# Two-layer attention and clustering block: another interleaving of scores, small statistics and feature pieces

## The chip, the cores and the metric

The kernel runs on one core of a Trainium2 chip. The metric is the device time of one execution in microseconds (us), the median of the executions shown. Five engines work side by side: TensorE (PE in the rows; PEld is its weight loading), VectorE (DVE), ScalarE (ACT), GpSimd (POOL) and SyncE (SP), which issues all DMAs.

## The reference

Sixteen samples of 384 channels and 32 x 32 = 1024 positions, all float32, go through two residual layers.

```python
x = x + attention(group_norm(x))     # 12 heads of 32, softmax over 1024 keys, projection
x = x + clustering(group_norm(x))    # 8 heads of 48, folded into 4 quarters of 256 positions
```

`group_norm` has 32 groups of 12 channels. The clustering layer computes features f and values v, averages f and v over 4 x 4 cells of each quarter (16 centres), takes the cosine of each position's feature with each centre, keeps for each position only the centre with the largest sigmoid, gathers values by it, spreads them back, and projects.

## The kernel before, in words

**Windows and steps.** Layer 0 of one sample runs beside layer 1 of the sample before it. One such round is a window: `first` (no layer 1), 14 `full` windows (a loop of 7 iterations with two windows each), `last`, and `tail` (layer 1 only). A window with attention has 48 steps S, 16 for each of three groups of four heads. A step of the attention takes one block of 128 keys against 512 queries for four heads h: four score matmuls (`scores`, L654 to L661, into three rotating banks), four exponentials on ACT (`weights`, L822 to L828), two running sums of 1024 numbers on POOL (L1222), and the weighted values of the step before (`weighted_values`, L663 to L678, called PV here). Score h waits for the exponential three scores before it (L659).

**Items.** Everything else that PE computes into the four `work` banks is an item of a fixed list. `window_work` (L83) writes it per step: three maxima (`max`, the largest score of each query, computed ahead of time, L456), then the first other item, the fourth maximum, and the remaining items. `attention_work` (L48) and `layer1_work` (L70) say which items fall due in which step; `QK_AT` (L45), `NUM_AT` (L40) and `fixed` (L72) hold the steps. Item i waits until item i - 4 has been read out (L537 to L542), by DVE for the kinds in `VECTOR` (L36) and by ACT for those in `SCALAR` (L37). All engines walk the same list, each in order.

**The order inside a step.** On PE (L680 to L698) it is: score 0, score 1, item 0, score 2, item 1, score 3, item 2, PV, the rest; here S0 S1 M0 S2 M1 S3 M2 PV, since items 0 to 2 are maxima. ACT (L838 to L867) takes the exponentials and its items in the matching order, with extras (`scalar_extras`, L135) between them. DVE (L1137 to L1148) takes its items in order and does one extra (`vector_extras`, L112) behind each; POOL has extras too (`pool_extras`, L150).

**Items that the change touches.** `qk` is a 512-column piece of keys or queries for a later head group (`qk_chunk`, L459); ACT rounds it (L758), DVE subtracts the rounded part (L920). `hs1` and `hs2` (L578, L581) turn channel moments into group statistics and back for layer 1, `gs1` and `gs2` for layer 0. `cenT`, `vc`, `cn`, `cb` (L590 to L606) make the centres; `centres` on POOL (L1198) takes a power of `cn`, and `centre_row` on DVE (L1130) waits for it in step 17. `fa` and `fb` (L611 to L617) are the features of one quarter: `fa` two output pieces of 256 columns in one bank, `fb` the third in the next step. ACT reads each piece twice, as square (L782) and with its bias (L783). `num`, `agg`, `MT`, `outa`, `outb` follow.

**Small pieces on DVE.** `channel_moments` (L889) adds the squared mean to each channel's variance, in two tensor_tensor instructions over three numbers a partition (L895, L896), in steps 9 (layer 1) and 15 (layer 0). `group_variance` (L901) and `group_shift` (L905) work on one number a partition with scalar_tensor_tensor (L902, L906). `link` (L883) makes DVE wait for its own instruction; `CHAIN_FULL` (L108) counts the links of a full window. `least` (L276) holds 16 numbers a partition, one beside the other: the smallest exponent term of each position and head, to which L1077 adds one.

## Time and profile before

| | us |
|---|---|
| median of 3 runs (5323.16 to 5331.45) | 5323.18 |
| the profiled execution's own time | 5331.53 |
| its span, first to last instruction | 5329.7 |
| PE busy | 5004.7 (94%) |
| DVE / ACT / POOL busy | 3451.1 / 2384.5 / 3497.8 |
| mean granted TensorE clock | 0.960 of 2.4 GHz |

The profile records one execution. Times of the trace are from the span's start. Busy time is the time in which an engine has an instruction under way; matmuls overlap, so it isn't a measure of how much faster PE could be. A row of the timeline reads: start, duration in us, engine, line of the kernel, operation, tile written <- tiles read, shapes, count, and in brackets the idle time before it with what ended it. The granted clock is a share of 2.4 GHz.

### The profile page before, as it was taken

What the parts mean: (1) busy time and instruction counts of PE and PEld (TensorE: products, weight loads), DVE (VectorE), ACT (ScalarE), POOL (GpSimd) and SP (SyncE); (2) the same over time, 40 slices, a digit from 0 to 9 for tenths busy, and PEclk for the clock granted to TensorE, in tenths of its full rate; (3) what the DMA queues carried; (4) which work ended last, traced back from release to release, by engine and by line L of the source; (5) the groups of instructions that cost most, each with busy time, mean ns of one, the idle gap of its engine ahead of it and who ended that gap; (6) DMA issues with size and microseconds to landing.
All of it is one profiled execution on the core that took longest, in us unless ns stands there. A gap on an engine that the chain in (4) does not pass through costs nothing.

```text
span 5329.7 us, 84030 instructions
## 1 busy us (share of the span) xinstructions
PE 5004.7 (94%) x22265; PEld 2681.4 (50%) x22265; DVE 3451.1 (65%) x5863; ACT 2384.5 (45%) x4855; POOL 3497.8 (66%) x1556
## 2 busy tenths in 40 slices
PE   7899999999999999999999999999999999999987
PEld 3345545455454554545545455454555545555445
DVE  4766676666766667666666666766666576666753
ACT  2544444444444444444444444444444444444442
POOL 1886676666666666666767666666666676666671
PEclk8999999999999999999999999999999999999998
DMA  3221221212112121122111212112121211212100
GB/s 95 58 53 41 56 51 29 63 37 66 45 31 61 33 70 41 31 61 49 54 47 25 70 42 57 42 37 66 33 62 37 59 48 30 65 33 66 31 25 12
DMA packets 118530, 254.86 MB, mean 48 GB/s; under 512 B 35200, under 2 KB 39936, under 8 KB 118016
## 3 DMA queue, kind: packets, MB, share of 16 engines
q1 hardware_dynamic: 118016, 248.88, 18.0%
q8 instruction: 216, 3.54, 0.3%
q14 instruction: 298, 2.44, 0.1%
HBM read 71.01 MB, written 25.17 MB: 18 GB/s over the span
## 4 chain that ended last, share of the span: by engine, by line
PE 77%; DVE 9%; issue 7%; ACT 3%; SPq 1%; POOL 1%; DMA 1%; ACTq 0%; DVEq 0%; POOLq 0%
PE bank L675 13%; PE bank L660 12%; PE bank L456 11%; PE bank L463 9%; PE bank L469 5%; PE bank L588 5%; PE bank L610 4%; PE bank L616 4%; DVE mx L911 3%; PE bank L647 2%; PE bank L635 2%; PE bank L566 2%; ACT prob L827 2%; PE bank L629 1%; PE bank L651 1%
## 5 line engine op out<-in xcount | busy, mean ns | idle before, releaser
L1222 POOL TENSOR_TENSOR psums<-psums,prob 128x1024 f32<-128x1024 f32 x1152 | 2699.2, 2366 | 664.3 <-ACT prob L827 656.2
L911 DVE TENSOR_REDUCE mx<-bank 128x1 f32<-128x512 f32 x3072 | 1997.4, 677 | 812.8 <-PE bank L456 760.4
L827 ACT ACTIVATE prob<-bank 128x512 f32<-128x512 f32 x3072 | 1618.6, 605 | 733.7 <-PE bank L660 690.6
L456 PE MATMUL bank<-ks,qs 96*128 96x512 f32 x3072 | 1410.4, 461 | 74.9 <-DVE mx L911 67.7
L660 PE MATMUL bank<-qs,ks 98*128 98x512 f32 x3072 | 1310.4, 467 | 119.0 <-ACT prob L827 111.0
L1222 POOL TENSOR_TENSOR psums<-prob 128x1024 f32<-128x1024 f32 x192 | 453.7, 2383 | 998.8 <-PE bank L566 918.5
L675 PE MATMUL bank<-prob,vt 128*32 128x512 f32 x6144 | 873.2, 642 | 0.0
L660 PEld LDWEIGHTS bank<-qs,ks 98*128 98x128 f32 x3072 | 577.6, 193 | 568.1 <-ACT prob L827 377.0
L456 PEld LDWEIGHTS bank<-ks,qs 96*128 96x128 f32 x3072 | 601.1, 196 | 387.3 <-DVE mx L911 173.6
L463 PE MATMUL bank<-xn,wqkv 128*128 128x512 f32 x1152 | 550.3, 615 | 13.7 <-DVE mx L911 9.7
L463 PEld LDWEIGHTS bank<-xn,wqkv 128*128 128x128 f32 x1152 | 214.3, 195 | 327.0 <-issue 260.7
L1100 DVE RECIPROCAL rden<-rden 128x128 f32<-128x128 f32 x384 | 360.3, 939 | 18.4 <-ACT rden L765 17.5
L616 PE MATMUL bank<-xn,wf 128*128 128x256 f32 x1152 | 309.0, 418 | 14.1 <-DVE mx L911 11.7
L469 PE MATMUL bank<-wqkv,xn 128*128 128x256 f32 (+2 forms) x1488 | 316.0, 350 | 4.0 <-DVE qst L924 3.5
L469 PEld LDWEIGHTS bank<-wqkv,xn 128*128 128x128 f32 x1488 | 234.6, 194 | 158.0 <-DVE mx L911 88.6
L616 PEld LDWEIGHTS bank<-xn,wf 128*128 128x128 f32 x1152 | 232.5, 209 | 122.6 <-issue 62.4
L610 PE MATMUL bank<-wv,xn 128*128 128x384 f32 x768 | 275.4, 496 | 0.0
L675 PEld LDWEIGHTS bank<-prob,vt 128*32 128x32 f32 x6144 | 123.9, 110 | 294.0 <-ACT prob L827 244.4
L588 PE MATMUL bank<-ao,wproj 128*128 128x512 f32 x576 | 268.5, 603 | 0.1
L782 ACT ACTIVATE sqt<-bank,cols 128x256 f32<-128x256 f32 x192 | 91.0, 474 | 352.4 <-PE bank L616 352.4
L1206 POOL TENSOR_TENSOR rn<-nsq,cst 128x16 f32<-128x16 f32 x64 | 185.8, 2903 | 49.4 <-DVE nsq L1040 49.4
L924 DVE TENSOR_TENSOR qst<-bank,qst 128x512 fp32r<-128x512 f32 x96 | 66.4, 692 | 225.2 <-ACT qst L758 203.9
(117 smaller groups left out, 3910.5 us busy)
## 6 DMA issues: line engine op xcount, KB each, us to landing
ks<-kst SPq DMA_DIRECT2D x576, 128.0 KB, 2.3
qs<-qst SPq DMA_DIRECT2D x1152, 64.0 KB, 2.0
xc<-x SPq DMA_DIRECT2D x75, 512.0 KB, 3.6
xr<-x SPq DMA_DIRECT2D x51, 512.0 KB, 4.5
y<-xr SPq DMA_DIRECT2D x48, 512.0 KB, 3.5
qs<-nmp SPq DMA_DIRECT2D x192, 8.0 KB, 1.8
wqkv<-qkv_t SPq DMA_DIRECT2D x1, 1728.0 KB, 10.1
cst<-consts SPq DMA_DIRECT2D x1, 604.5 KB, 6.3
```

What stands on the lines that cost most here:

```text
L456: return mm(out, qs[0:96, half_buf, h, qt * P:qt * P + P], ks[0:96, buf, h, kh * 512:kh * 512 + 512], start=True, stop=True)
L463: last = mm(out[:, :], wqkv[:, k, w0 + g * P:w0 + g * P + P], xn[:, k, n0:n0 + 512], start=(k == 0), stop=(k == KC - 1))
L469: last = mm(out[:, 0:c1 - c0], xn[:, k, t * P:t * P + P], wqkv[:, k, 2 * C + c0:2 * C + c1], start=(k == 0), stop=(k == KC - 1))
L588: last = mm(out[:, :], wproj[:, k, oc * P:oc * P + P], ao[:, k, half * 512:half * 512 + 512], start=(k == 0), stop=(k == KC - 1))
L610: last = mm(out[:, 0:C], xn1[:, k, hf * P:hf * P + P], wv[:, k, :], start=(k == 0), stop=(k == KC - 1))
L616: last = mm(out[:, e * QT:e * QT + QT], wf[:, k, d * P:d * P + P], xn1[:, k, :], start=(k == 0), stop=(k == KC - 1))
L660: mm(score[(4 * S + h) % 3][:, :], ks[0:KROWS, win.ks(g), h, kb * P:kb * P + P], qs[0:KROWS, (2 * g + half) % 3, h, :], start=True, stop=T ...
L675: last = mm(obank[r, :], vt0[:, tkb, tg * P + 32 * h:tg * P + 32 * h + 32], prob[:, (2 * T + h // 2) % 6, (h % 2) * 512:(h % 2) * 512 + 51 ...
L827: nc.scalar.activation(prob[:, (2 * S + h // 2) % 6, (h % 2) * 512:(h % 2) * 512 + 512], score[(4 * S + h) % 3][:, :], ACT.Exp, scale=SCAL ...
L911: return v.tensor_reduce(mx[:, half, i, m % 2:m % 2 + 1], out[:, :], AX.X, ALU.max)
L1100: ins = v.reciprocal(r, r)
L1222: nc.gpsimd.tensor_tensor(psums[:, p, :], so_far, prob[:, (2 * S + p) % 6, :], ALU.add).then_inc(sum_done, 1)
```

## The change

The step's order becomes score 0, item 0, score 1, item 1, score 2, item 2, score 3, PV, the rest, and ACT follows it. `fa`, `fb` and `fc` are three items of 256 columns each, the first two in the step where `fa` was, the third where `fb` was; each k of `fa` waits only for its own part of xn1. `qk` pieces 1 and 2 of the first head group move one step earlier, `hs2`, `cenT` and `vc`, `cn` and the extras `pooled` (ACT) and `centres` (POOL) one step later. Three tensor_scalar instructions with per-partition scalars replace L895 and L896, and tensor_scalar replaces the two scalar_tensor_tensor of the group statistics. `least` gets a step of two numbers.

```diff
-SCALAR = (... "cenT", "fa", "fb", "v", "sT", "aT", "bT")
+SCALAR = (... "cenT", "fa", "fb", "fc", "v", "sT", "aT", "bT")
-QK_AT = {4: 3, 10: 0, 12: 1, 14: 2, 19: 3, 23: 0, 27: 1, 29: 2, 35: 3, 41: 0, 44: 1, 46: 2}
+QK_AT = {4: 3, 10: 0, 11: 1, 13: 2, 19: 3, 23: 0, 27: 1, 29: 2, 35: 3, 41: 0, 44: 1, 46: 2}
 def layer1_work(S):
-    fixed = {9: ("hs1 0",), 11: ("hs2 0",), 13: ("cenT 0", "vc 0"), 15: ("cn 0",), 18: ("cb 0",)}
+    fixed = {9: ("hs1 0",), 12: ("hs2 0",), 14: ("cenT 0", "vc 0"), 16: ("cn 0",), 18: ("cb 0",)}
-        out += [("fa", q)] * (S == n - 4) + [("fb", q)] * (S == n - 3) + [("nrm", q)] * (S == n - 2)
+        out += [("fa", q), ("fb", q)] * (S == n - 4) + [("fc", q)] * (S == n - 3) + [("nrm", q)] * (S == n - 2)
-CHAIN_FULL = 47
+CHAIN_FULL = 45
 def scalar_extras(kind):
-        at[12].append(("pooled", 0))
+        at[13].append(("pooled", 0))
 def pool_extras(kind):
-        at[15].append(("centres", 0))
+        at[16].append(("centres", 0))
-        least, share = (sb(name, [P, 16])[:, :] for name in ("least", "share"))
+        least, share = sb("least", [P, 16, 2])[:, :, 0], sb("share", [P, 16])[:, :]
 ...
-                    elif kind in ("fa", "fb"):
-                        if kind == "fa":
-                            pe.wait_ge(xn1_ready, win.count1(12, 3 * a + 3))
-                        for e, d in enumerate((0, 1) if kind == "fa" else (2,)):
-                            for k in range(KC):
-                                last = mm(out[:, e * QT:e * QT + QT], wf[:, k, d * P:d * P + P], xn1[:, k, :],
-                                          start=(k == 0), stop=(k == KC - 1))
+                    elif kind in ("fa", "fb", "fc"):
+                        d = ("fa", "fb", "fc").index(kind)
+                        for k in range(KC):
+                            if d == 0:
+                                pe.wait_ge(xn1_ready, win.count1(12, 3 * a + k + 1))
+                            last = mm(out[:, 0:QT], wf[:, k, d * P:d * P + P], xn1[:, k, :], start=(k == 0), stop=(k == KC - 1))
                     elif kind == "nrm":
-                        pe.wait_ge(freed_act, win.freed(win.number(("fb", a)))[1])
+                        pe.wait_ge(freed_act, win.freed(win.number(("fc", a)))[1])
 ...
                         scores(S, 0)
-                        scores(S, 1)
                     for kind, a in items[0:1]:
                         fill(S, kind, a)
                     if win.attends:
-                        scores(S, 2)
+                        scores(S, 1)
                     for kind, a in items[1:2]:
                         fill(S, kind, a)
                     if win.attends:
-                        scores(S, 3)
+                        scores(S, 2)
                     for kind, a in items[2:3]:
                         fill(S, kind, a)
+                    if win.attends:
+                        scores(S, 3)
 ...
-                link(v.tensor_tensor(msq[:, :], mv[:, :, 0], mv[:, :, 0], ALU.mult))
-                v.tensor_tensor(mv[:, :, 1], mv[:, :, 1], msq[:, :], ALU.add).then_inc(ready, 1)
+                for k in range(KC):
+                    last = v.tensor_scalar(mv[:, k, 1:2], mv[:, k, 0:1], mv[:, k, 0:1], mv[:, k, 1:2], ALU.mult, ALU.add)
+                last.then_inc(ready, 1)
 ...
-                link(v.scalar_tensor_tensor(out=g_var, in0=g_mean, scalar=g_mean, in1=g_sq, op0=ALU.mult, op1=ALU.subtract))
+                link(v.tensor_scalar(g_var, g_mean, g_mean, g_sq, ALU.mult, ALU.subtract))
 ...
-                v.scalar_tensor_tensor(out=g_shift, in0=g_mean, scalar=-1.0, in1=g_scale,
-                                       op0=ALU.mult, op1=ALU.mult).then_inc(ready, 1)
+                v.tensor_scalar(g_shift, g_mean, -1.0, g_scale, ALU.mult, ALU.mult).then_inc(ready, 1)
```

On ACT the order becomes exponential 0, item 0, exponential 1, extra 0, item 1, exponential 2, extra 1, item 2, exponential 3, and each feature piece is read by its own pair of conversions.

## Rows read from the trace of the kernel before

**Rows 1.** The page: busy us of each engine, share of the span, instructions.
```profile
PE 5004.7 (94%) x22265; PEld 2681.4 (50%) x22265; DVE 3451.1 (65%) x5863; ACT 2384.5 (45%) x4855; POOL 3497.8 (66%) x1556
```

**Rows 2.** Waits: engine, line, for whom; us in total, times, longest.
```profile
PEld bank L660 <- ACT prob L827: 377.0, 733, 5.5
...
PEld bank L456 <- DVE mx L911: 173.6, 214, 6.1
...
DVE mx L911 <- PE bank L456: 760.4, 537, 6.8
```

**Rows 3.** Timeline of step 8 of one full window.
```profile
2016.21 0.19 PEld L660 LDWEIGHTS bank<-qs,ks 98*128 98x128 f32 x1 [0.24 <-issue]
...
2016.68 0.19 PEld L660 LDWEIGHTS bank<-qs,ks 98*128 98x128 f32 x1
...
2016.80 2.06 ACT L827 ACTIVATE prob<-bank 128x512 f32<-128x512 f32 x4 [2.92 <-PE bank L660]
...
2017.45 0.19 PEld L660 LDWEIGHTS bank<-qs,ks 98*128 98x128 f32 x1 [0.35 <-ACT prob L827]
2017.56 0.19 PEld L456 LDWEIGHTS bank<-ks,qs 96*128 96x128 f32 x1
...
2018.10 0.16 PEld L675 LDWEIGHTS bank<-prob,vt 128*32 128x32 f32 x8 [0.36 <-ACT prob L827]
```

**Rows 4.** Timeline of steps 15 and 16 of the same window.
```profile
2066.19 4.67 POOL L1222 TENSOR_TENSOR psums<-psums,prob 128x1024 f32<-128x1024 f32 x2 [1.15 <-ACT prob L827]
...
2067.15 1.44 DVE L895 TENSOR_TENSOR msq<-mv 128x3 f32<-128x3 f32 x1
...
2068.62 2.27 DVE L896 TENSOR_TENSOR mv<-mv,msq 128x3 f32<-128x3 f32 x1
...
2071.54 0.29 PEld L456 LDWEIGHTS bank<-ks,qs 96*128 96x128 f32 x1 [3.31 <-DVE mx L911]
```

**Rows 5.** Stretches: steps 11, 12, sum of 9 to 12, the slow stretch.
```profile
core 0: us, PE busy (x) PEld busy (x) DVE busy (x) ACT busy (x) POOL busy (x), PEclk, DMA share, GB/s
...
2035.80:2042.50 6.70, 5.33 (x30) 3.06 (x28) 5.62 (x9) 2.94 (x6) 5.18 (x3) 1.00 0.25 79
2042.50:2049.90 7.40, 7.40 (x23) 2.93 (x23) 6.22 (x16) 3.15 (x7) 4.12 (x3) 0.77 0.13 24
sum 28.10, PE 25.69 PEld 11.80 DVE 25.16 ACT 11.15 POOL 18.63; mean PE 6.42 PEld 2.95 DVE 6.29 ACT 2.79 POOL 4.66
...
2071.50:2078.30 6.80, 6.76 (x19) 3.71 (x20) 3.14 (x6) 1.79 (x3) 1.64 (x1) 0.50 0.39 87
```

**Rows 6.** Single lines: duration min/median/max in ns, first and last start.
```profile
L903 DVE TENSOR_SCALAR gst<-gst x32: 145/146/146, 28.6 to 5224.3; 32x1 f32<-32x1 f32 x32
...
L902 DVE SCALAR_TENSOR_TENSOR gst<-gst x32: 209/854/1192, 28.4 to 5224.0; 32x1 f32<-32x1 f32 x32
...
L906 DVE SCALAR_TENSOR_TENSOR gst<-gst x32: 150/826/1803, 29.5 to 5225.1; 32x1 f32<-32x1 f32 x32
...
L1031 DVE SCALAR_TENSOR_TENSOR xr<-bank,cols,xr x96: 651/751/752, 351.0 to 5219.3; 128x512 f32<-128x512 f32 x96
...
L1077 DVE TENSOR_SCALAR least<-least x64: 164/992/8909, 479.7 to 5307.0; 128x16 f32<-128x16 f32 x64
```

**Rows 7.** Timeline: maxima of steps 10 and 19, their idle before.
```profile
2029.66 0.19 PEld L456 LDWEIGHTS bank<-ks,qs 96*128 96x128 f32 x1 [0.60 <-DVE mx L911]
...
2095.10 0.19 PEld L456 LDWEIGHTS bank<-ks,qs 96*128 96x128 f32 x1 [0.57 <-DVE bdc L1046]
```

**Rows 8.** Timeline of step 17: exponentials and the load of score 3.
```profile
2081.37 2.08 ACT L827 ACTIVATE prob<-bank 128x512 f32<-128x512 f32 x4
...
2082.04 0.19 PEld L660 LDWEIGHTS bank<-qs,ks 98*128 98x128 f32 x1 [1.17 <-ACT prob L827]
```

**Rows 9.** Timeline of step 22: load of `xc` and its normalization.
```profile
2113.76 0.45 SPq L419 DMA_DIRECT2D xc<-x  x1
...
2117.85 0.82 ACT L800 ACTIVATE xn<-xc,sc 128x512 f32<-128x512 f32 x1 [3.83 <-DMA xc<-x]
```

More of the change, by code:

```diff
@@ L36 @@
 VECTOR = ("max", "nm", "qk", "gs1", "gs2", "hs1", "hs2", "proj", "cn", "cb", "nrm", "num", "agg", "MT", "outa", "outb", "bw")
-SCALAR = ("den", "va", "vb", "v8", "vc", "cenT", "fa", "fb", "v", "sT", "aT", "bT")
+SCALAR = ("den", "va", "vb", "v8", "vc", "cenT", "fa", "fb", "fc", "v", "sT", "aT", "bT")
 MAX0, MAX1 = 5, 13
@@ L776, in take @@
                             ins = nc.scalar.activation(csqt[:, k, :], c, ACT.Square, bias=bf_c[:, k:k + 1])
-                    elif kind in ("fa", "fb"):
+                    elif kind in ("fa", "fb", "fc"):
                         if a and kind == "fa":
                             act.wait_ge(work_ready, win.ready(win.number(("num", a - 1))))
-                        for e, k in enumerate((0, 1) if kind == "fa" else (2,)):
-                            c = out[:, e * QT:e * QT + QT]
-                            nc.scalar.activation(sqt[:, k, :], c, ACT.Square, bias=bf_c[:, k:k + 1])
-                            ins = nc.scalar.activation(ft[:, k, :], c, ACT.Identity, bias=bf_c[:, k:k + 1])
+                        k = ("fa", "fb", "fc").index(kind)
+                        nc.scalar.activation(sqt[:, k, :], out[:, 0:QT], ACT.Square, bias=bf_c[:, k:k + 1])
+                        ins = nc.scalar.activation(ft[:, k, :], out[:, 0:QT], ACT.Identity, bias=bf_c[:, k:k + 1])
                     elif kind == "v":
@@ L842, in window @@
                         weights(S, 0)
-                        weights(S, 1)
                     else:
@@ L849, in window @@
                         take(S, kind, a)
+                    if win.attends:
+                        weights(S, 1)
                     for kind, a in waiting[0:1]:
                         extra(kind, a)
+                    for kind, a in items[1:2]:
+                        take(S, kind, a)
                     if win.attends:
                         weights(S, 2)
-                    for kind, a in items[1:2]:
-                        take(S, kind, a)
                     for kind, a in waiting[1:2]:
                         extra(kind, a)
+                    for kind, a in items[2:3]:
+                        take(S, kind, a)
                     if win.attends:
                         weights(S, 3)
-                    for kind, a in items[2:3]:
-                        take(S, kind, a)
                     if S % 8 == 0 and (S and win.attends or not S and win.second):
```

## The prediction

> **What bounds the kernel now.** I read the page first, then the waits, then one ordinary step of the timeline, then the places where steps are far longer than their work. TensorE (PE) is busy for 94% of the span [rows 1], so it is the resource, but the sum of its waits says where time can come from. The longest is the weight load of a score matmul waiting for a softmax exponential on ScalarE (ACT): 733 times in 768 steps, 377.0 us; the next is the maxima matmul waiting for VectorE (DVE), 173.6 us in 214 waits, while DVE itself idles 760.4 us for PE [rows 2]. So PE sets the time, in its own order, with one small hole in nearly every step and some large ones in a few steps.
>
> **The small hole.** Three score banks rotate, so the fourth score S3 needs the exponential of S0. In [rows 3] S0's matmul starts with the load of S1 at 2016.21; its exponential starts 0.59 later (2016.80), and S3's load comes at +1.24 after 0.35 idle. S3's matmul starts with the next load, at +1.35; M2 follows 0.23 later (2016.21 to 2016.68 is two issues of 0.23), and the first load of the weighted values (PV) stands at 2018.10, +1.89.
>
> **The large holes.** In step 15 two DVE instructions over 3 numbers a partition, L895 and L896, take 1.44 and 2.27 us, ending about when the two POOL additions (4.67 us from 2066.19) end; the maximum's matmul of step 16 then comes after 3.31 us of idle weight loader [rows 4]. Their shortest is 163 ns. Behind that hole the granted clock is 0.50 for 6.80 us, that is 1.2 instead of 2.4 GHz [rows 5]. L902 and L906 show the same stretching (0.21 to 1.19, 0.15 to 1.80 us), L903, a tensor_scalar on one number, never (145 to 146 ns in 32) [rows 6].
>
> **The change part by part**, against the profiled execution: span 5329.7, its own time 5331.5, which is 8.3 over the median of the runs, 5323.2. I subtract the sum from that median too. There are 16 windows of 48 attention steps; layer 1 works beside them in 15, and the moments and group statistics of layer 0, in steps 15 to 19, in 15 too.
>
> *Alternation.* The order becomes S0 M0 S1 M1 S2 M2 S3 PV. S3 stands six issues of 0.23 behind S0, +1.40, later than the +1.35 that the exponential allows; PV's load follows 0.32 behind, +1.72 instead of +1.89. Gain 0.17 a step. ACT loses nothing: its four exponentials take 2.06 in a row, 0.52 each, and scores now come every 0.47. Not every step can use it: in steps 9 to 12 DVE is busy for 25.16 of 28.10 us [rows 5], and 18, 19, 28, 29 carry long DVE pieces, 8 of 48. So 733 x 40/48 = 611 waits x 0.17 = **104 us**. Bounds: 0, if S3 stays as late, and 733 x 0.35 = 257, if the whole hole closed.
>
> *M0 ahead of S1.* Where M0 waits for DVE, S1 no longer goes ahead of it into the hole: 0.23 each. The 214 waits of a maximum are 13 a window over four maxima; I give M0 five: 5 x 16 x 0.23 = **18 us lost** (bounds 0 and 13 x 16 x 0.23 = 48). Queued behind M0 on PE are all four exponentials but one, and so POOL's first addition.
>
> *Moments.* Gone are L895, L896 and one link; three tensor_scalar with pointer scalars come. No row has such an instruction on one SBUF input. From below, L903 at 0.15; from above, L896 at 2.27 each. Nearest is L1031, which reads a pointer scalar and one SBUF tensor and never stretches (651 to 752 ns in 96, POOL or not) [rows 6]; I take 0.21, the least of L902, which has a pointer scalar. The hole 3.3 closes, the slow stretch gives back half of 6.8 = 3.4, less 0.5 for the new instructions: 6.2 x 15 windows = **93 us**.
>
> *Group statistics.* L902 and L906 become tensor_scalar: about 0.21 and 0.15. What they hold up is the maximum in steps 10 and 19, 0.60 and 0.57 idle [rows 7]; 0.5 each x 2 x 15 = **15 us**. Their bounds are 0 and 2 x 0.6 x 15 = 18.
>
> *Steps 11 to 16.* Key chunk 1 moves from step 12 to 11 and query chunk 2 from 14 to 13; hs2, pooled, cenT with vc, cn and centres go one step later. Matmuls, conversions and DMAs are as many. Step 11 and 12 show PE at 5.33 of 6.70 us and, in step 12, a clock of 0.77 [rows 5]; the heavy DVE step gets the long matmuls. At most DVE's own idle of 28.10 - 25.16 = 2.9 us a window is to be had, at least nothing; DVE stays the limit, so 1.0 x 15 = **15 us**. Moved past: SP issues its query stack after step 8, well ahead of step 13; POOL's centres now waits for cn in step 16, where it has no addition; DVE's centre row in 17 waits for it, with the maxima of 17 queued behind. PE reaches cn some 3 us into step 16 and POOL's power took 1.64, so it is there before step 17 begins; if not, each us late costs 15.
>
> *Features in three pieces.* The matmuls are the same. Today `fa` leaves ACT four conversions, or two more behind those of the step before, ahead of the next exponential: in step 17 the exponentials start only at 2081.37, behind them, and S3's load idles 1.17 [rows 8], against 0.35 ordinarily. With 256 columns the first pair runs under the second piece's matmuls. Of 0.8 I take 0.5 in three quarters of a window: 3 x 0.5 x 15 = **22 us**; bounds 0 and 0.8 x 45 = 36. The other quarter, step 22, is held by a load of `xc` issued at 2113.76 and normed at 2117.85, ACT idle 3.83 [rows 9]; no piece shortens that chain, and it takes back the alternation's gain of two steps, 2 x 0.17 x 15 = **5 us**. The pieces' extra bank and the finer waits for xn1 lie behind conversions long done: nothing, or 0.23 where M2 must wait for one.
>
> *`least` with a step of two.* L1077 took 0.16 to 8.9 us (median 0.99) [rows 6]. No row shows a stepped tensor_scalar; from nothing to the hole of a few steps, 0.6 x 15 = 9. I take nothing, since its longest waits lie in step 22 under ACT's wait for the DMA. The Trainium skill, Advanced Engine Details and Errata, 2x-2p Requirements, asks for both sides in SBUF and an even outermost count and names no step; by it the stepped form would contend as before, which is again nothing. Without that rule it might free those 9.
>
> Sum: 104 - 18 + 93 + 15 + 15 + 22 - 5 = **226 us**; 5331.5 - 226 = 5105.5, and from the median 5323.2 - 226 = **5097 us**.
>
> **The rivals.**
> *Pointer scalars wait for POOL too.* Then three waits of 2.27 stand where two stood: the 93 turn into 2.3 x 15 = 34 lost, the 15 of the statistics go: 5097 + 93 + 34 + 15 = 5239. Against it L1031 and L903; for it only that no row has two pointer scalars. 0.10.
> *The score wait stays.* If loads or ACT run later than in [rows 3], S3 waits as now: 5097 + 104 = 5201. For it: the margin is 0.05 us. 0.12.
> *The clock gives more.* With fewer holes the low stretches in steps 12 and 23 go as well, 3.4 us at 0.50 each or a little more: 2 x 2 x 15 = 60, 5037. 0.13.
> *Slower: the maxima come too early for DVE.* M2 is issued 0.41 us sooner (+1.17 for +1.58) and DVE must have emptied its bank. Where it hasn't, PE waits with S3 queued behind, and the step loses 0.41 instead of gaining 0.17. The other terms give 226 - 104 = 122; with n of 733 steps losing, the total is -122 - 0.17 (733 - n) + 0.41 n, zero at n = 425. All 733: 5323 - 122 + 301 = 5502. Against it: 214 such waits now and 760.4 us of DVE idling for PE [rows 2]. 0.04.
> *It does nothing,* as everything is retaken by another wait: 5323. 0.01.
>
> **Numbers.** 0.60 for the forecast, 0.10, 0.12, 0.13, 0.04 and 0.01 for the others. Faster by over 0.2% (about what a measurement of this kernel can tell from no change): 0.60 + 0.10 + 0.12 + 0.13 less a little for mixtures = 0.94; slower 0.04; within 0.02. The range takes in the score-wait case (5201) and the clock case (5037), with the terms' own bounds around both: 5010 to 5210.
>
> **What would show it.** Right: waits of score loads on ACT fall from 733 to under 200; the three new moment instructions take about 0.2 us each, with POOL running; the hole before the maximum of step 16 and the clock of 0.50 behind it are gone; an ordinary step is 0.17 shorter; S3's idle in 17, 29 and 35 shrinks. Wrong: stretched tensor_scalars with pointer scalars; PE waiting for DVE before M0 or M2 in more than twice 214 cases; new low-clock stretches.

## The result, and the profile after

The changed kernel takes **5126.4 us** (median of 4 runs, 5121.6 to 5135.1) against 5323.2 (4 runs, 5317.5 to 5331.5): a ratio of 0.9631, 95% interval 0.9611 to 0.9651, or 197 us less. The forecast was 5097, a sum of 226 us. Its profiled execution took 5130.8 us with a span of 5129.0.

The page after, busy time of each engine, to be held against [rows 1]:

```profile
PE 4870.6 (95%) x22265; PEld 2703.1 (53%) x22265; DVE 3363.0 (66%) x5895; ACT 2391.5 (47%) x4855; POOL 3498.8 (68%) x1556
```

The work is the same to the instruction on PE, ACT and POOL. PE's busy time fell by 134 us, the span by 201. An estimate of the clock's share is 63 us, half of the 126 us (427.2 before, 300.7 after) that the trace shows less at a granted clock of 0.50. The waits after, to be held against [rows 2] (engine, line, for whom; us in total, times, longest):

```profile
DVE mx L911 <- PE bank L456: 676.6, 486, 6.8
...
PEld bank L456 <- DVE mx L911: 143.3, 229, 4.7
PEld bank L659 <- ACT prob L826: 123.4, 272, 4.7
```

The wait of a score's load for an exponential, 733 times and 377.0 us before, is down to 272 times and 123.4. A maximum's load waits for DVE about as often as before (229 times for 214) and for less time in all (143.3 us for 173.6). The timeline of step 8 of the window that [rows 3] show (start, us, engine, line; the idle before in brackets):

```profile
1932.98 0.19 PEld L659 LDWEIGHTS bank<-qs,ks 98*128 98x128 f32 x1 [0.24 <-issue]
1933.41 0.19 PEld L456 LDWEIGHTS bank<-ks,qs 96*128 96x128 f32 x1 [0.24 <-issue]
...
1933.64 0.19 PEld L659 LDWEIGHTS bank<-qs,ks 98*128 98x128 f32 x1
...
1933.99 2.06 ACT L826 ACTIVATE prob<-bank 128x512 f32<-128x512 f32 x4 [2.92 <-PE bank L659]
...
1934.64 0.19 PEld L659 LDWEIGHTS bank<-qs,ks 98*128 98x128 f32 x1
1934.82 0.40 PE L659 MATMUL bank<-qs,ks 98*128 98x512 f32 x1
...
1935.14 0.16 PEld L674 LDWEIGHTS bank<-prob,vt 128*32 128x32 f32 x8 [0.32 <-ACT prob L826]
```

From the load of M0, which now comes where S1's came, S3's matmul is at +1.41 (1934.82 less 1933.41) and the weighted values' load at +1.73: forecast were +1.40 and +1.72. Step 8 lasts 5.84 us instead of 6.01.

The lines that became tensor_scalar, and `least` with its step of two (duration min/median/max in ns), against [rows 6]:

```profile
L896 DVE TENSOR_SCALAR mv<-mv x96: 262/265/274, 26.6 to 5024.4; 128x1 f32<-128x1 f32 x96
L903 DVE TENSOR_SCALAR gst<-gst x32: 264/264/266, 29.0 to 5027.1; 32x1 f32<-32x1 f32 x32
L907 DVE TENSOR_SCALAR gst<-gst x32: 204/204/206, 30.2 to 5028.3; 32x1 f32<-32x1 f32 x32
L1077 DVE TENSOR_SCALAR least<-least x64: 164/1107/6821, 463.4 to 5106.3; 128x16 f32<-128x16 f32 x64
```

The four instructions that these replace (L895, L896, L902, L906) were stretched beside POOL's additions. None of the 160 new ones is, and by the times of the trace 105 of them (59 of L896, 30 of L903, 16 of L907) ran beside an addition; those of step 9 mostly didn't, and prove nothing. L1077 is stretched as before.

Where the time went is best read step by step. The table gives the mean length of a step (from its first score load to that of the next) over the 14 full windows, in brackets how much of it the granted clock was 0.50 (1.2 GHz), where that is 0.5 us or more; the columns behind the first are parts of the change alone, told of below, and the whole.

```
step  before      alternation scalars     moved items  pieces      all
 8    6.01        5.84        6.01        5.99         6.00        5.84
 9    6.51        6.51        6.76        6.51         6.51        6.76
10    6.40 (1.0)  7.72 (3.4)  6.97 (2.4)  6.51 (1.2)   6.61 (1.5)  8.50 (5.4)
11    7.07        6.72        6.76        8.53         6.99        8.25
12    7.47 (3.9)  8.10 (4.6)  7.58 (4.1)  4.29         7.41 (3.7)  4.05
13    8.49        8.49        8.49        6.70         8.49        7.14 (0.5)
14    5.68        5.52        5.68        7.94         5.68        7.71
15    3.69        3.79        3.69        3.11         3.69        2.95
16    11.55 (6.3) 11.13 (4.9) 5.83        12.41 (6.6)  11.60 (6.3) 6.39
18    7.56        7.31        7.56        8.41 (1.7)   8.37 (1.6)  7.63 (0.6)
19    9.38        9.87        8.70        9.16 (0.5)   9.08        8.68
28    8.17        8.17        8.17        8.17         9.73        9.54
29    8.96        8.96        8.96        8.96         8.15        8.15
window 326.2      320.8       320.8       326.8        326.0       313.1
```

Of the 13.1 us that a window lost, step 16 gave 5.2 and nineteen ordinary steps, each 0.15 to 0.24 us shorter as forecast, 3.5. Steps 9 to 15 come to nothing together. Most of the rest lies in steps 17, 19, 23, 25, 35 and 37, each 0.6 to 0.9 us shorter. One place had not been forecast: step 10 is 2.1 us longer, with 4.4 us more of the low clock; at half the speed that is an estimated 2.2 us, so all of it. Before, 4 of the 14 full windows had a low stretch in step 10, and the one shown here is one of them; after, all 14 have. The stretches of steps 10 and 16 of the window of [rows 4], before (from:to, length, then PE, PEld, DVE, ACT and POOL busy, granted clock, DMA share, GB/s):

```profile
2028.29:2035.83 7.54, 7.36 (x25) 2.97 (x22) 7.23 (x12) 2.13 (x4) 7.03 (x5) 0.77 0.00 0
...
2067.81:2079.73 11.92, 9.05 (x29) 5.34 (x29) 6.80 (x9) 3.54 (x7) 4.70 (x3) 0.71 0.33 74
```

and the same view of the changed kernel, steps 9, 10, 12 and 16:

```profile
1938.82:1945.58 6.76, 5.53 (x38) 2.94 (x36) 6.37 (x15) 2.94 (x6) 2.75 (x2) 1.00 0.37 86
1945.58:1954.56 8.98, 8.80 (x25) 3.61 (x22) 6.66 (x12) 2.39 (x4) 7.15 (x4) 0.62 0.10 10
1962.81:1966.86 4.05, 4.05 (x24) 2.34 (x22) 3.67 (x9) 2.55 (x5) 1.69 (x1) 1.00 0.02 4
1984.45:1990.83 6.38, 6.37 (x35) 4.29 (x35) 3.89 (x8) 4.64 (x10) 5.34 (x3) 1.00 0.39 87
```

In step 9 DVE is busy for 6.37 of 6.76 us; in step 10 PE is busy nearly throughout, 8.80 of 8.98 us, at a mean clock of 0.62.

### The profile page after: what moved, and what is told of

It reads as the page before. It is cut to its first block, busy times and chain, and to the rows that moved or that the text cites. A ratio compares the mean times of both kernels' runs of the same rounds, so it can differ in the third digit from the quotient of the medians.

```text
span 5129.0 us, 84258 instructions
## 1 busy us (share of the span) xinstructions
PE 4870.6 (95%) x22265; PEld 2703.1 (53%) x22265; DVE 3363.0 (66%) x5895; ACT 2391.5 (47%) x4855; POOL 3498.8 (68%) x1556
## 4 chain that ended last, share of the span: by engine, by line
PE 79%; DVE 9%; issue 6%; ACT 2%; SPq 1%; POOL 1%; DMA 1%; DVEq 0%; ACTq 0%; POOLq 0%
PE bank L674 13%; PE bank L456 12%; PE bank L659 12%; PE bank L463 10%; PE bank L610 5%; PE bank L588 5%; PE bank L469 5%; PE bank L616 3%; DVE mx L911 3%; PE bank L646 2%; PE bank L634 2%; PE bank L621 2%; PE bank L628 2%; PE bank L566 1%; PE bank L635 1%
## 5 line engine op out<-in xcount | busy, mean ns | idle before, releaser
L456 PE MATMUL bank<-ks,qs 96*128 96x512 f32 x3072 | 1388.7, 454 | 63.0 <-DVE mx L911 38.7
L659 PE MATMUL bank<-qs,ks 98*128 98x512 f32 x3072 | 1393.4, 454 | 39.2 <-ACT prob L826 31.5
L674 PE MATMUL bank<-prob,vt 128*32 128x512 f32 x6144 | 849.7, 626 | 0.0
L456 PEld LDWEIGHTS bank<-ks,qs 96*128 96x128 f32 x3072 | 595.1, 194 | 467.9 <-issue 167.3
L659 PEld LDWEIGHTS bank<-qs,ks 98*128 98x128 f32 x3072 | 590.3, 192 | 323.3 <-ACT prob L826 123.4
L463 PE MATMUL bank<-xn,wqkv 128*128 128x512 f32 x1152 | 552.0, 616 | 29.6 <-DVE mx L911 25.7
L463 PEld LDWEIGHTS bank<-xn,wqkv 128*128 128x128 f32 x1152 | 215.3, 196 | 322.0 <-issue 238.4
L616 PE MATMUL bank<-xn,wf 128*128 128x256 f32 x1152 | 293.7, 398 | 31.4 <-DVE xr L1068 15.5
L616 PEld LDWEIGHTS bank<-xn,wf 128*128 128x128 f32 x1152 | 218.0, 196 | 111.0 <-issue 54.5
```

Of the source, the lines that this page charges most:

```text
L456: return mm(out, qs[0:96, half_buf, h, qt * P:qt * P + P], ks[0:96, buf, h, kh * 512:kh * 512 + 512], start=True, stop=True)
L463: last = mm(out[:, :], wqkv[:, k, w0 + g * P:w0 + g * P + P], xn[:, k, n0:n0 + 512], start=(k == 0), stop=(k == KC - 1))
L616: last = mm(out[:, 0:QT], wf[:, k, d * P:d * P + P], xn1[:, k, :], start=(k == 0), stop=(k == KC - 1))
L659: mm(score[(4 * S + h) % 3][:, :], ks[0:KROWS, win.ks(g), h, kb * P:kb * P + P], qs[0:KROWS, (2 * g + half) % 3, h, :], start=True, stop=T ...
L674: last = mm(obank[r, :], vt0[:, tkb, tg * P + 32 * h:tg * P + 32 * h + 32], prob[:, (2 * T + h // 2) % 6, (h % 2) * 512:(h % 2) * 512 + 51 ...
```

## The experiments: each part alone

Four kernels are the kernel before with one part of the change. Their runs of the kernel before had a median of 5320.3.

**Alternation alone**, in short form.

```diff
-    scores(S, 0); scores(S, 1); fill(items[0:1]); scores(S, 2); fill(items[1:2]); scores(S, 3); fill(items[2:3])
+    scores(S, 0); fill(items[0:1]); scores(S, 1); fill(items[1:2]); scores(S, 2); fill(items[2:3]); scores(S, 3)
```

(the same on ACT, with `weights` and `take`)

> The kernel before with the alternating order alone (PE and ACT). Theory A, an issue-order effect of its own: every step whose fourth score waited gains 0.17 us, all 48 steps of 16 windows at most: 16 x 48 x 0.17 = 130, less what DVE-bound steps keep, so 5323 - 104 to - 130, 5193 to 5219; the hole of step 16 and the slow stretch behind it stay, the waits of score loads on ACT fall from 733 to some 270. Rival B, the order only helps once DVE's stretched instructions are gone: 5270 or more. Rival C, the order is also what makes step 10 slow (it has 5.4 us at 1.2 GHz in every full window of the changed kernel, against 1.0 before): then 5.4 us of slow clock in step 10 show here too, and the gain is some 25 us less.

Measured: 5256.8 (ratio 0.9882, 0.9864 to 0.9901), 63 us less. The waits of this kernel (engine, line, for whom; us, times, longest):

```profile
PEld bank L456 <- DVE mx L913: 203.2, 252, 6.5
...
PEld bank L660 <- ACT prob L828: 126.4, 273, 4.3
```

The wait on ACT is gone to the same extent as in the whole change, so this part does that alone. Outside steps 9 to 19 a full window gets 6.5 us shorter, 91 us in 14. Of these 6.5, 1.4 lie in steps 0 and 37, where 2.0 us of low clock are gone. Over the whole window 28 steps are 0.15 to 0.24 us shorter, 0.19 in the mean, 75 us in all. The first and the last window give nothing there (0.1 shorter and 1.1 longer). Inside steps 9 to 19 a window gets 1.1 us longer; step 10 alone grows by 1.32, with 3.4 us of the low clock instead of 1.0.

Maxima wait for DVE 252 times instead of 214, 203.2 us instead of 173.6. Sorted by their place in the step (36 waits lie ahead of the first window), these 30 us are mostly not M0's: M0 waits 29 times as before (54.9 us for 51.3), M1 67 times for 52 (55.6 us for 40.7), M2 29 times for 10 (11.6 for 4.2), M3 91 for 87 (69.1 for 65.8). All of M0, M1 and M2 are issued sooner than in the old order, and the one that meets DVE in step 10 is M1.

**Scalars alone**: the moments and the group statistics.

```diff
-                link(v.tensor_tensor(msq[:, :], mv[:, :, 0], mv[:, :, 0], ALU.mult))
-                v.tensor_tensor(mv[:, :, 1], mv[:, :, 1], msq[:, :], ALU.add).then_inc(ready, 1)
+                for k in range(KC):
+                    last = v.tensor_scalar(mv[:, k, 1:2], mv[:, k, 0:1], mv[:, k, 0:1], mv[:, k, 1:2], ALU.mult, ALU.add)
+                last.then_inc(ready, 1)
...
-                link(v.scalar_tensor_tensor(out=g_var, in0=g_mean, scalar=g_mean, in1=g_sq, op0=ALU.mult, op1=ALU.subtract))
+                link(v.tensor_scalar(g_var, g_mean, g_mean, g_sq, ALU.mult, ALU.subtract))
...
```

> The kernel before with tensor_scalar for the moments and for the group statistics, nothing else. Theory A: the stretching of L895 and L896 in step 15 is what made the hole of step 16 and the slow clock behind it; both go, 5.2 to 6.2 us in 15 windows, and the statistics give up to 1 more: 5323 - 78 to - 108, 5215 to 5245. Rival B: another wait ends in the same place (the bank of the maximum, the exponentials), step 16 keeps over 2 us of its hole and the time is 5280 or more. Rival C: the new moments in step 9, where POOL is idle, take 0.64 us for 0.33 and hold up DVE there; then step 10 shows the slow clock in more windows than before (6 of 14) although the order is the old one.

Measured: 5238.6 (0.9844, 0.9821 to 0.9867), 82 us less. The timeline of this kernel's step 15 on DVE, with two of POOL's additions (4.71 us from 2023.46) running beside it as in [rows 4]:

```profile
2024.17 0.23 DVE L893 BATCH_NORM_AGGREGATE mv<-st 128x2 f32<-128x12 f32 x2
2024.43 0.64 DVE L896 TENSOR_SCALAR mv<-mv 128x1 f32<-128x1 f32 x3
2024.98 1.28 DVE L911 TENSOR_REDUCE mx<-bank 128x1 f32<-128x512 f32 x2
```

and its stretch of step 16, in the columns of the stretches above:

```profile
2025.09:2030.91 5.82, 5.82 (x29) 3.71 (x29) 3.63 (x7) 3.32 (x7) 4.73 (x3) 1.00 0.35 77
```

0.64 us for the three stand where 1.44 and 2.27 stood, the hole of 3.31 is gone, and so is the low clock behind it: step 16 is 5.7 us shorter. Step 19 got 0.68 shorter, more than the 0.5 it was given. Step 9 got 0.25 longer, since the two tensor_tensor there take 0.33 (no addition of POOL's is running) and three tensor_scalar 0.64. Step 10, which was also given 0.5, got 0.57 longer, with 2.4 us of low clock instead of 1.0.

**Moved items alone**: the key and query chunks, hs2, pooled, cenT with vc, cn and centres.

```diff
-QK_AT = {4: 3, 10: 0, 12: 1, 14: 2, 19: 3, 23: 0, 27: 1, 29: 2, 35: 3, 41: 0, 44: 1, 46: 2}
+QK_AT = {4: 3, 10: 0, 11: 1, 13: 2, 19: 3, 23: 0, 27: 1, 29: 2, 35: 3, 41: 0, 44: 1, 46: 2}
...
-    fixed = {9: ("hs1 0",), 11: ("hs2 0",), 13: ("cenT 0", "vc 0"), 15: ("cn 0",), 18: ("cb 0",)}
+    fixed = {9: ("hs1 0",), 12: ("hs2 0",), 14: ("cenT 0", "vc 0"), 16: ("cn 0",), 18: ("cb 0",)}
...
```

> The kernel before with only the moved items (qk 1 and 2 a step earlier; hs2, pooled, cenT, vc, cn, centres a step later). Theory A: steps 11 to 14 even out and the slow clock of step 12 goes, 1 to 2 us a window: 5293 to 5308. Rival B: DVE is the limit of steps 9 to 13 whatever the order, so nothing comes out: within 5 us of 5323. Rival C: the move puts more PE work behind the DVE-bound step 11 and the slow clock only changes its step, to 10: 5323 to 5345. Step 16 keeps its hole in all three, since cn leaves step 15 but L895 and L896 stay.

Measured: 5337.5 (1.0037, 1.0017 to 1.0057), 17 us **more**. Steps 11 to 14 do gain 1.25 together, and the low clock of step 12 is gone. But steps 15 to 18 give it back, 1.35: step 15 is shorter, so that the moments meet POOL's additions earlier in their run. The timelines of this kernel's step 15 on POOL and on DVE:

```profile
2063.17 4.68 POOL L1222 TENSOR_TENSOR psums<-psums,prob 128x1024 f32<-128x1024 f32 x2 [2.83 <-ACT prob L827]
...
2063.25 2.33 DVE L895 TENSOR_TENSOR msq<-mv 128x3 f32<-128x3 f32 x1
2065.61 2.27 DVE L896 TENSOR_TENSOR mv<-mv,msq 128x3 f32<-128x3 f32 x1
```

L895 starts 0.08 us behind the first addition instead of 0.96 and takes 2.33 us instead of the 1.44 of [rows 4], in every full window; step 16 is 0.86 longer. Step 18 is 0.85 longer, and 2.2 us of low clock appear in steps 18 and 19; no row ties these to L895. The traces show less of a loss than the medians do: a window is 0.6 us longer, 9 us in 14.

**Pieces alone**: features in three pieces.

```diff
-        out += [("fa", q)] * (S == n - 4) + [("fb", q)] * (S == n - 3) + [("nrm", q)] * (S == n - 2)
+        out += [("fa", q), ("fb", q)] * (S == n - 4) + [("fc", q)] * (S == n - 3) + [("nrm", q)] * (S == n - 2)
```

> The kernel before with the features in three items. Theory A, as predicted: the exponentials of the following step start earlier, 0.5 us in three quarters of 15 windows, 5301. Rival B, seen in the changed kernel's trace: in step 28 the second piece needs the bank of outa, which DVE frees late behind the stretched similarity instructions (1.51 us of idle weight loader), so quarter 2 loses 1.5, the others gain 0.5 to 0.7: in all within 8 us of 5323.

Measured: 5322.6 (1.0007, 0.9995 to 1.0018): nothing. Steps 17, 29 and 35 shrink by 0.52, 0.81 and 0.80, as steps with a shorter wait should; step 28 grows by 1.56 and step 18 by 0.81, with 1.7 us of low clock in steps 18 and 19. The timeline of step 28 of the whole change shows where the second piece stands:

```profile
2072.70 1.82 DVE L1079 SCALAR_TENSOR_TENSOR simm<-ch_a,least 128x256 f32<-128x256 f32 x1
...
2074.64 0.87 DVE L1068 SCALAR_TENSOR_TENSOR xr<-bank,cols,xr 128x256 f32<-128x256 f32 x2
...
2075.57 1.16 PEld L616 LDWEIGHTS bank<-xn,wf 128*128 128x128 f32 x6 [1.51 <-DVE xr L1068]
```

The second piece needs the bank in which `outa` lies, and DVE takes that out only behind L1079, itself 1.82 us long beside POOL.

The four alone come to 63 + 82 - 17 - 2 = 126 us, the whole to 197. By the spans of the profiled executions it is 163 of 201. So the parts don't add up, by 38 to 71 us. By the window means 2.8 us a window are missing in the sum; steps 12, 18, 23 and 25, where some of these kernels have low clock, hold 3.8, and the others take 1.0 of it back. Some parts were also taken out of the whole; the scalars were not, so what they are worth inside it is not measured.

## The experiments: a part taken out of the whole

**The old places of the moved items, and the features in two pieces** (the diffs above, reversed, each on the changed kernel).

> The changed kernel with the moved items put back (qk 1 in step 12, qk 2 in 14, hs2 in 11 and so on). Alone on the kernel before the move cost 0.9 us a window (20 us). Theory A, it costs here too: 5126 - 10 to - 25. Rival B, with the alternation and the scalars in place it is worth its 1 us a window, as the prediction had it, because it takes the slow clock out of step 12 (3.9 us of 1.2 GHz before, none in the changed kernel): 5126 + 15 to + 40. Rival C, it makes the slow clock of step 10 (5.4 us a window): then step 10 falls from 8.5 to under 7.5 us here.

Measured for the old places: 5152.5 (0.9668, 0.9618 to 0.9718). In this company the moved items are worth 26 us by the medians and 20 by the ratios, where alone they cost 17; the intervals of the ratios overlap, while the times themselves (5148.8 to 5155.3 and 5121.6 to 5135.1) don't. The whole window is 1.25 us longer here (314.3 for 313.05), which is 17 us in 14. Steps 11 to 14 give the same 1.3 us as alone. Steps 15 to 18 change sign: 1.35 lost alone, 0.67 gained here. With the scalars there is nothing left in step 15 that a shorter step can stretch, which bears on step 16 (0.86 lost alone, 0.41 here); over half of the change of sign is step 18's (0.85 lost alone, 0.24 gained here), and its cause stays open.

> The changed kernel with the features in two items again. Theory A, from the kernel before with three items alone (quarter 2 lost 0.75 us, quarters 0 and 3 gained 0.3 to 0.8, 1 and the clock the rest; within 0.1%): 5126 within 8 us. Rival B, the pieces gain what was predicted, 22 us, once the other parts are in: 5148. Step 28 should fall from 9.5 to about 8.2 us and step 29 rise by 0.8.

Measured for two pieces: 5129.6 (0.9618, 0.9565 to 0.9670): the pieces are worth nothing here either.

**The old order everywhere.**

> The changed kernel with the old order S0 S1 M0 S2 M1 S3 M2 on TensorE and ScalarE in every step; all else as changed. Theory A, the alternation is worth what it gave on its own (63 us): 5126 + 63 = 5189. Theory B, it is worth its full 0.15 to 0.24 us in nearly every step once the stretched DVE instructions and the old places of steps 11 to 16 are gone, 14 windows of some 7 us and the ends: 5126 + 105 = 5231, with step 10's slow-clock share back from 5.4 us to about 2.4 and step 12 short as in the changed kernel. Rival C, the moved items need the alternation to be worth anything: then more than 5126 + 63 + 46 = 5235, with a slow stretch back in step 12 or 18.

Measured: 5207.6 (0.9771, 0.9745 to 0.9796). The alternation is worth 81 us here (75 by the ratios): between the two expectations. Per window it is the same 5.4 us as alone, and its price is the same too: step 10 is 7.17 us without it and 8.50 with it, 2.9 and 5.4 of them at 0.50. Here M0 does wait more with the alternation (46 times and 36.7 us for 10 times and 11.1, most of it in step 23). The rival that the moved items need it has nothing for it: step 12 stays at 4.29 without a low clock. So what belongs together is among the other three: with moved items, scalars and pieces but no alternation the gain is 122 us, where these parts alone come to 82 - 17 - 2 = 63. That it is the pair of moved items and scalars is likely, since the pieces are worth nothing in either company, but the two were not run without the pieces.

**tensor_tensor moments in step 9 only**, where POOL has no addition at that moment.

```diff
+                if ready is mv1_ready:
+                    link(v.tensor_tensor(msq[:, :], mv[:, :, 0], mv[:, :, 0], ALU.mult))
+                    v.tensor_tensor(mv[:, :, 1], mv[:, :, 1], msq[:, :], ALU.add).then_inc(ready, 1)
+                    return
```

> The changed kernel with tensor_tensor for layer 1's moments in step 9 alone (POOL does not run there, so L895 and L896 took 0.33 us together against 0.64 now), tensor_scalar elsewhere. Theory A: the 0.3 us more that DVE takes in step 9 widen PE's hole there and are what makes step 10 run at 1.2 GHz (5.4 us a window): step 9 goes from 6.76 to 6.51, the slow clock of step 10 becomes shorter, to 3.4 us as with the alternation alone or less, 1 to 2.5 us a window: 5126 - 15 to - 35. Rival B: only the 0.25 us of step 9 come back: 5126 - 4. Rival C: the slow clock stays and nothing is measurable.

Measured: 5115.9 (0.9603, 0.9553 to 0.9653), 10 us less than the whole change in medians, while the intervals overlap; 1.4 of the 2.2 us that the window is shorter lie in steps 23 and 31, where this edit changes nothing. In the trace step 9 is at 6.51 again and the low clock of step 10 falls from 5.4 to 3.9 us; the two old instructions take 161 to 163 and 163 to 165 ns in 16.

**`fa` ahead of `outa` and `outb`**, in steps 28 and 34: what was meant.

```diff
-        others.sort(key=lambda x: x[0] == "qk" and x[1] != 3)
+        others.sort(key=lambda x: (x[0] == "qk" and x[1] != 3, x[0] != "fa" or ("outa", 0) not in others and ("outa", 1) not in others))
```

> The changed kernel with fa ahead of outa and outb in steps 28 and 34 (fa fourth, outa and outb behind the fourth maximum, fb last), so that fb takes the bank of fa, which ACT frees early, and not that of outa. Theory A: the bank of outa is what fb waits for (1.51 us of idle weight loader in step 28): step 28 falls from 9.5 to about 8.2 us: 5126 - 15 to - 22. Rival B: DVE is late in any case behind the stretched L1077 and L1079, and the wait of 1.2 us moves to step 29's maxima: within 6 us of 5126.

Measured: 5129.1 (0.9626, 0.9576 to 0.9676). The edit moves nothing. Python empties a list while it sorts it, so `others` has no `outa` in it when the key looks, and the list of items comes out as the changed kernel's, item for item; the trace has the second piece behind `outb` as before, with the same wait of 1.50 us. So neither expectation was tested. What was run is the changed kernel again, and it shows how well two traces of one program agree: the window is 312.1 us for 313.05, of which 0.70 lies in step 23 and 0.33 in step 31. Differences in these two steps are not read as effects below.

## The experiments: the low clock of step 10

**The old order in steps 9 and 10 alone** (`scores` and `weights` choose by the step's number).

> The changed kernel with the old order in steps 9 and 10 alone. The changed kernel spends 5.4 us of step 10 at the 0.50 clock, against 1.0 before, 3.4 with the alternation alone and 2.4 with the scalars alone. Theory A, issuing M0 ahead of S1 does it: TensorE is done sooner with the part of step 9 that it can do and stands longer in one place behind DVE's maxima. Then the slow share falls back to about 2.4 us and step 10 from 8.50 to about 7.0; steps 9 and 10 lose at most 0.17 each: 1.2 x 15 = 18 us faster, 5108. Theory B, the slow share comes from step 9 lasting as long as DVE, whatever the order: slow share 5 or more, time 5126 to 5131.

Measured: 5104.5 (0.9588, 0.9563 to 0.9612), 22 us less than the whole change, with intervals that just touch. The window is 2.53 us shorter, 1.51 of it in step 10 and 1.11 in steps 23 and 31. Steps 9 and 10 of one window:

```profile
1931.10:1937.90 6.80, 5.74 (x39) 2.90 (x37) 6.40 (x15) 2.94 (x6) 2.62 (x2) 1.00 0.37 86
1937.90:1945.40 7.50, 7.32 (x24) 2.80 (x23) 6.62 (x12) 2.17 (x4) 7.11 (x4) 0.77 0.00 0
```

Step 9 is as long as with the alternation, 6.76 in the mean: DVE is busy in it for 6.40 us and sets it. Step 10 falls from 8.50 to 6.99, its low clock from 5.4 to 2.4 us, as expected of the first theory in its numbers. The edit moves all three of M0 to M2, and the maximum that waits in step 10 is M1, so it doesn't show that M0 is the one that matters. What differs is how PE waits. The timeline of the weight loader from the end of step 9 into step 10, the whole change first (step 10 begins at 1945.58),

```profile
1942.65 0.19 PEld L456 LDWEIGHTS bank<-ks,qs 96*128 96x128 f32 x1 [0.84 <-DVE mx L911]
1943.51 0.74 PEld L469 LDWEIGHTS bank<-wqkv,xn 128*128 128x128 f32 x6 [0.67 <-DVE mx L911]
1945.30 0.26 PEld L475 LDWEIGHTS bank<-mv,cst 128*32 128x32 f32 x6 [1.05 <-issue]
...
1946.95 0.29 PEld L456 LDWEIGHTS bank<-ks,qs 96*128 96x128 f32 x1 [0.84 <-DVE mx L911]
```

then the same view with the old order in these two steps (line numbers one higher, step 10 from 1937.87):

```profile
1935.79 0.74 PEld L470 LDWEIGHTS bank<-wqkv,xn 128*128 128x128 f32 x6 [0.51 <-DVE mx L920]
1937.59 0.26 PEld L476 LDWEIGHTS bank<-mv,cst 128*32 128x32 f32 x6 [1.05 <-issue]
...
1939.24 0.19 PEld L457 LDWEIGHTS bank<-ks,qs 96*128 96x128 f32 x1 [0.60 <-DVE mx L920]
```

With the alternation PE has less left to do when it meets DVE, and each wait there is longer (0.67 for 0.51, 0.84 for 0.60). In this window of the whole change the clock falls at 1946.2, within the wait of 0.84; over the 14 windows its low stretch begins 0.4 to 2.0 us into step 10.

**One pooling sum from step 9 to step 10**, where DVE stands idle for 2.99 us ahead of L923.

```diff
-        at[9] += [("moments1", 0), ("pool", 0), ("pool", 1)]
-        at[10] += [("shift1", 0), ("pool", 2)]
+        at[9] += [("moments1", 0), ("pool", 0)]
+        at[10] += [("pool", 1), ("shift1", 0), ("pool", 2)]
...
+                            if waiting[:1] == [("pool", 1)]:
+                                extra(*waiting.pop(0))
```

> The changed kernel with one of DVE's three pooling sums (1.21 us) moved from step 9, where DVE is busy for 6.38 of 6.80 us, to step 10 behind the channel statistics of the next image, where DVE stands idle for 2.99 us. Theory A, DVE's load in step 9 makes TensorE's idles there and these the slow clock of step 10: step 9 falls from 6.76 to about 5.6, the slow share of step 10 from 5.4 to under 2 and step 10 from 8.50 to about 7: 2.6 x 15 = 39 us faster, 5087. Theory B, the clock of step 10 falls for another reason: step 9 alone gives 1.1 x 15 = 16 us, 5110. Theory C, the sum is only waited for elsewhere (step 11's maxima behind it): 5126.

Measured: 5089.4 (0.9559, 0.9535 to 0.9583), 37 us less than the whole change, with 39 expected; but the steps share it otherwise than expected. The stretches of steps 9 and 10:

```profile
1928.39:1935.15 6.76, 5.53 (x38) 2.94 (x36) 6.37 (x15) 2.94 (x6) 2.75 (x2) 1.00 0.37 86
1935.15:1940.68 5.53, 5.53 (x25) 2.66 (x23) 5.37 (x11) 2.07 (x4) 5.14 (x4) 1.00 0.00 0
```

Step 9 doesn't change at all, 6.76: the sum that was moved had begun only 0.48 us before its end. PE enters step 10 as early, but DVE is then 1.2 us further on, so that the maximum of 1946.95 above waits for nothing, and the load of L463 behind the weighted values idles 0.84 us (issue) instead of 1.66 (for DVE). PE is busy for all of the 5.53 us and, in this window, at full clock. The mean low clock of step 10 is 1.2 us instead of 5.4, its length 6.06 instead of 8.50. So most of the 5.4 us hung on these two waits together. The second begins 3.6 us into step 10 of this window and the low stretches begin before that, so it can't be what starts them; that the first does is the likely reading, and was not tested apart from the second.

**Three mends at once**: the pooling sum, tensor_tensor in step 9, and the second piece of quarter 2's features in step 29 instead of 28.

```diff
-        out += [("fa", q), ("fb", q)] * (S == n - 4) + [("fc", q)] * (S == n - 3) + [("nrm", q)] * (S == n - 2)
+        out += [("fa", q)] * (S == n - 4) + [("fb", q)] * (S == n - (3 if q == 2 else 4)) + [("fc", q)] * (S == n - 3)
```

> The changed kernel with three mends. (1) The pooling sum moved from step 9 to step 10 (5089 on its own). (2) tensor_tensor moments in step 9, where POOL has no addition at that moment: step 9 falls from 6.76 to 6.51, some 4 us. (3) The second piece of the features of quarter 2 goes from step 28, where it waits 1.51 us for DVE to take outa out of its bank, to step 29 ahead of the third piece. Theory A, the wait for that bank is all that the pieces lost in step 28: steps 28 and 29 together fall from 17.69 to about 16.2 us, 1.5 x 15 = 22 us, and the whole comes to 5063. Rival B, the stretched DVE work of step 28 (1.15 and 1.82 us beside POOL's additions) holds the step whatever TensorE does: steps 28 and 29 stay at 17.1 or more, as with two pieces, and the whole comes to 5077 to 5085.

Measured: **5083.0** (0.9548, 0.9526 to 0.9570), the fastest kernel here by its median, though its interval overlaps that of the pooling sum alone. Steps 9 and 10 did as hoped (6.51 and 5.74). The third mend did nothing: step 28 fell from 9.54 to 6.88 and step 29 rose from 8.15 to 11.11, 2.2 us of it at the low clock. The rows of DVE's work take as long as they did. Its timeline at the start of step 29:

```profile
2058.40 1.82 DVE L1083 SCALAR_TENSOR_TENSOR simm<-ch_a,least 128x256 f32<-128x256 f32 x1
2060.34 0.88 DVE L1072 SCALAR_TENSOR_TENSOR xr<-bank,cols,xr 128x256 f32<-128x256 f32 x2
```

and that of the weight loader, whose maxima (L456) are now held by it; by the list of items, the first of them is the one that now takes the bank of `outa`:

```profile
2059.79 0.19 PEld L659 LDWEIGHTS bank<-qs,ks 98*128 98x128 f32 x1
2061.34 0.19 PEld L456 LDWEIGHTS bank<-ks,qs 96*128 96x128 f32 x1 [1.35 <-issue]
...
2062.49 0.19 PEld L456 LDWEIGHTS bank<-ks,qs 96*128 96x128 f32 x1 [0.86 <-DVE mx L915]
```

Whoever came next to the bank of `outa` waited for DVE. The bank was where the wait showed, not what caused it. The rival had this right, with 17.1 or more for the two steps (18.0 came) and 5077 to 5085 for the whole.

## Why the prediction was right, and where its terms were off

The whole: 197 us measured, 226 forecast, and the range held 5126. The two large mechanisms, the fourth score's wait on ACT and the stretched moments with the low clock behind them, are as predicted. That the sum came so near is in part luck: it priced each part against the kernel before, and priced so the parts measure 126 us (163 by the profiled executions). Between 38 and 71 us came from the parts' company, for which it had no term. Two of its signs failed: 272 score loads still wait for ACT, where under 200 were forecast, and new low-clock stretches appeared, which it had listed under *wrong*. The terms, by what each part is worth alone and inside the whole:

- *Alternation* with *M0 ahead of S1*, 104 - 18 = 86: 63 alone, 81 inside. The 0.17 a step was right for its reason: +1.41 and +1.73 in [rows 3]'s step, and 0.19 in the mean of 28 steps. Its count was too high: 38 steps in 16 windows were priced, 28 in 14 came, 75 us. That 6.5 us a window outside steps 9 to 19 is close to the forecast's 104 / 16 owes 1.4 to steps 0 and 37 and their clock. The term that was mis-sized most is *M0 ahead of S1*, which counted 0.23 for each M0 that waits, 80 of them; alone, M0 waited 29 times and 3.6 us longer in all. The runs show other costs in its place: M1 and M2, also issued sooner, waited 22 us longer, and step 10 got 2.4 us more of low clock, alone, and 2.5 inside. Putting the old order back in two steps of 48 gained 22 us.
- *Moments*, 93, and *Group statistics*, 15: 82 alone, forecast 108; not measured inside. Step 16 gave 5.7 us, forecast 6.2; L896 takes 0.265 us, not 0.21, and has two pointer scalars (a tensor_scalar on 32x1 takes 0.145 with none, L903 before, 0.204 with one, L907, and 0.264 with two, L903 now). Step 19 gave its 0.5 and more, step 10 didn't. What was left out altogether is that step 9, where POOL wasn't adding, had nothing stretched: there the new form costs 0.3 us more, and step 10 has 1.4 us more of low clock. The least of L895 is 161 ns; the 163 given for both is L896's.
- *Steps 11 to 16*, 15: 26 inside, 17 lost alone. The mechanism given, DVE's idle time in steps 9 to 12, does shrink as told, by 0.85 us a window alone (2.37 to 1.52) and 1.11 inside (4.76 to 3.65). With it goes the low clock of step 12, 3.9 us alone and 3.7 inside, for which the term had nothing; the runs don't part the two. That it costs time alone was not foreseen: the prediction priced each part against the kernel before, and this one's sign depends on which others are in.
- *Features in three pieces*, 22 - 5: nothing, alone and inside. The gains of 0.5 to 0.8 in steps 17, 29 and 35 were right. The step that failed is "The pieces' extra bank and the finer waits for xn1 lie behind conversions long done: nothing, or 0.23". The bank that the second piece takes holds `outa`, which DVE takes out only behind L1079, and step 28 pays 1.4 to 1.6 us. With the piece moved away a maximum waits for the same bank, so the cost is DVE's row of work there.
- *`least` with a step of two*, nothing: L1077's median is 1107 ns and its longest 6821, against 992 and 8909. It is stretched as before. The Trainium skill, Advanced Engine Details and Errata, 2x-2p Requirements, names no step among what it asks for, and these figures agree with it. The step was not run by itself.

Of the rivals, *pointer scalars wait for POOL too* falls with 262 to 274 ns in the 59 of L896 that ran beside an addition, and *the score wait stays* with 733 to 272. *Slower: the maxima come too early* is there on a small scale: with the alternation alone M2 waits for DVE 29 times instead of 10, not in hundreds of steps. *The clock gives more* came half true: step 12's low stretch did go, with the moved items and not with fewer holes; step 23's fell from 4.6 to 2.9 us; step 10's grew. Added over the whole span the low clock fell from 427 to 301 us.

## What to carry to other kernels

An edit to a list from which the program is made is read in the list that comes out: one run here was the changed kernel again, and its time alone would have passed for a result of nothing. Price a part of a change in the company of the others: the moved items lost 17 us alone and won 20 to 26 with the other parts in. When a reordering closes small holes on the engine that sets the time, look for the step where that engine will now catch up with another, and move work of the other engine out of that place; here 1.2 us of DVE work moved by one step was worth 37 us. And a wait for a bank names the instruction that empties it, so ask what stands in front of that instruction before moving the one that waits: the third mend moved the wait and not its cause.

## What the hardware showed that was not expected

- The granted clock's low stretches move as well as vanish. Low-clock time appeared in steps 18 and 19 with the moved items (2.2 us) and with the pieces (1.7), where the kernel before had none. And a small cause can free much: with DVE 1.2 us further on, step 10 lost 4.2 us of low clock.
- A tensor_scalar of one number a partition with pointer scalars is not held by POOL's additions: 262 to 274 ns in the 59 of L896 that ran beside one, 204 to 206 in 16 of L907. The tensor_tensor that it replaces is: L896 before took 2.26 to 2.27 us beside an addition and 163 to 166 ns elsewhere. With none (L903 before), one (L907) and two pointer scalars (L903 after) a tensor_scalar on 32x1 takes 145, 204 and 264 ns, 60 ns more for each.
